# Moving weight folding into the mixing loop, and feed-forward's first step into attention's last steps

## The diff under test

The upward matrix is folded first, and only 14 of the 48 units stand in the prologue; mixing waits for eight. The others are issued at the end of mixing's steps 1 to 11, the path products of the downward table go to GpSimd in step 1, and GpSimd's splitting of the output and attention weights is spread over mixing's steps 2 to 5. The block products and the transposes of the folded matrices stand in attention's step 2, in eight pieces: TensorE to a PSUM bank, ScalarE out of it, and GpSimd splits the pieces in high and low parts at the end of four attention steps. The first two inputs are loaded early, and small weights are loaded over ScalarE's queue.

In attention's last steps stand the statistics, normalising and transposes of feed-forward's first step, four of its eight up products, three splits of the gelu's output and one down product. Its PSUM banks are shared between the transposes and the up products (two pairs that alternate). The text's tokens are feed-forward's last step but one.

```diff
-    for x, i in (("dn", 0), ("dn", 1), ("up", 0), ("dn", 2), ("up", 1), ("up", 2)):
+    for x, i in (("up", 0), ("dn", 0), ("dn", 1), ("dn", 2), ("up", 1), ("up", 2)):
...
+    def weights_piece(pe, i):
+        bank = FOLD_BANKS[i % 2]
+        wait_since(pe, k.piece_out, i - 1)
+        if i < 4:
...
+            for j in range(2):
+                last = through_block(pe, "dn", 2 * i + j, k.psum[:, bank, D * j:D * j + D])
+        else:
+            a, h = PIECES[i - 4]
+            for j in range(4):
+                last = pe.transpose(k.psum[:, bank, P * j:P * j + P], k.fold_up_last[:, 4 * h + j, P * a:P * a + P], k.ident[:])
+        last.then_inc(k.piece_ps, 1)
...
+    def leave_piece(act, i):
+        act.wait_ge(k.piece_ps, i + 1)
+        act.activation(whole_piece(i), k.psum[:, FOLD_BANKS[i % 2]], ACT.Copy).then_inc(k.piece_out, 1)
+    def split_piece(pool, i):
+        pool.wait_ge(k.piece_out, 8)
+        pool.tensor_scalar(piece(0, i), whole_piece(i), 1.0, 0.0, ALU.mult, ALU.add).then_inc(piece_hi, 1)
+        pool.wait_ge(piece_hi, i + 1)
+        pool.tensor_tensor(piece(1, i), whole_piece(i), piece(0, i).bitcast(F32), ALU.subtract).then_inc(k.piece_lo, 1)
...
     def sync(sp):
-        for x in ("dn", "up"):
+        k.load_x(sp, Batch(0))
+        for x in ("up", "dn"):
             sp.dma_start(coef[x][:], io[f"coef_{x}"]).then_inc(coef_in, 16)
+        sp.dma_start(table["up"], io["table_up"]).then_inc(table_in["up"], 16)
+        sp.dma_start(fold["up"][0][:], io["w_exp"].rearrange("(f p) c -> p f c", p=P)).then_inc(fold_in["up"], 16)
...
+EARLY_UNITS = 14
+UNITS = {1: (14, 22), 2: (22, 30)} | {3 + i: (30 + 2 * i, 32 + 2 * i) for i in range(9)}
+FOLDED_AT = 13
...
+            k.cross_units(act, units_of(turn))
...
+            k.fold_units(dve, units_of(turn))
+            if turn.is_step(TXT_AT - 2):
+                k.text_stats(dve)
...
     def tensor(pe):
-        pe.wait_ge(k.split_lo, 3)
+        pe.wait_ge(k.split_lo, 2)
         pe.wait_ge(k.zeroed, 3)
-        pe.wait_ge(k.dn_lo, 2)
+        pe.wait_ge(k.folded, 8)
+        pe.wait_ge(k.crossed, 8)
...
+            if turn.is_step(1):
+                k.paths_dn(pool)
+            if turn.is_step(2):
+                k.split_out()
+                k.split_att(0)
+            if turn.is_step(3):
+                k.split_att(1)
+                k.small_rows()
+            if turn.at in (4, 5):
+                k.split_att(turn.at - 2)
...
             if turn.is_step(2):
                 guard_mix(act)
+                for i in range(2):
+                    k.leave_piece(act, i)
                 act.wait_ge(s["v_txt_ps"], 1)
...
+                for i in range(2, 8):
+                    k.leave_piece(act, i)
...
+            if turn.is_step(BATCH + 2):
+                for c in range(2):
+                    k.feed_first["up"](pe, c)
...
-                    if starts(max_b) and i == 8:
+                    if starts(max_b) and i in PIECE_AT:
+                        k.weights_piece(pe, PIECE_AT.index(i))
+                    if starts(max_b) and i == 11:
                         project_b_v()
...
+                if 4 <= b.n < 8:
+                    for i in range(2):
+                        k.split_piece(pool, 2 * (b.n - 4) + i)
...
+PIECE_AT = (3, 4, 5, 6, 7, 8, 9, 10)
...
+EARLY_UP, EARLY_SPLIT, EARLY_DOWN = 4, 3, 1
...
-    XT, UB, YB = (0, 1), (4, 5), ((6, 7), (2, 3))
+    XU, YB = ((0, 1), (4, 5)), ((2, 3), (6, 7))
...
+    def is_txt(b):
+        return b.n == FF_STEPS - 2
...
-                if b.n == FF_STEPS - 1:
+                if is_txt(b):
```

More of the change, by code:

```diff
@@ L149, in build @@
         with ExitStack() as early:
+            k.fold_up_last = sb("fold_up_last", [P, 8, UP_COLS], F32, early)
+        with ExitStack() as early:
             k.table = {x: sb(f"table_{x}", [P, HID * D // P], F32, early) for x in ("up", "dn")}
@@ L256, in unit, with cross_units @@
     def unit(x, i, f):
-        return k.psum[:, f, 0:UP_COLS] if x == "up" and i == 0 else fold[x][i % 2][:, f, :]
+        if x == "up" and i in (0, LAST + 1):
+            return k.psum[:, f, 0:UP_COLS] if i == 0 else k.fold_up_last[:, f, :]
+        return fold[x][i % 2][:, f, :]
+    def cross_units(act, units):
+        for u in units:
+            (x, i, s), n, f = steps[u // 8], u // 8, u % 8
+            bit = 1 << (s - IN_BLOCK)
+            if x == "dn" and i == 0 and f == 0:
+                act.wait_ge(fold_in[x], 16)
+            if i:
+                act.wait_ge(folded, 8 * order[x, i - 1] + (f ^ bit) + 1)
+            elif x == "up":
+                act.wait_ge(block_ps["up"], (f ^ bit) + 1)
+            wait_since(act, folded, u + 1 - N_CROSS)
+            act.activation(cross[:, f % N_CROSS, 0:cols[x]], unit(x, i, f ^ bit), ACT.Copy,
+                           scale=coef[x][:, s - IN_BLOCK, f, 1:2]).then_inc(crossed, 1)
@@ new lines, in fold_units @@
+    def fold_units(dve, units):
+        for u in units:
+            (x, i, s), n, f = steps[u // 8], u // 8, u % 8
+            dve.wait_ge(crossed, 8 * n + (f | 1 if (x, i) == ("up", 0) else f) + 1)
+            if i:
+                dve.wait_ge(folded, 8 * order[x, i - 1] + f + 1)
+            elif x == "up":
+                dve.wait_ge(block_ps["up"], f + 1)
+            if (x, i) == ("up", LAST) and f == 0:
+                dve.wait_ge(block_ps["up"], 8)
+            dve.scalar_tensor_tensor(
+                out=unit(x, i + 1, f), in0=unit(x, i, f), scalar=coef[x][:, s - IN_BLOCK, f, 0:1],
+                in1=cross[:, f % N_CROSS, 0:cols[x]], op0=ALU.mult, op1=ALU.add).then_inc(folded, 1)
@@ new lines, in bias_gelu, with text_stats @@
+    def bias_gelu(dve):
+        dve.wait_ge(small_in, 64)
+        dve.wait_ge(folded, 48)
+        dve.tensor_tensor(k.b_gelu[:], k.fold_up_last[:, :, D], up_bias[:], ALU.add).then_inc(k.b_gelu_ready, 1)
+    def text_stats(dve):
+        dve.wait_ge(txt_in, 16)
+        for t in range(4):
+            dve.bn_stats(txt_stats[:, t], txt[:, t]).then_inc(stats_txt, 1)
+        dve.wait_ge(stats_txt, 4)
+        for t in range(4):
+            dve.bn_aggr(txt_mv[:, t], txt_stats[:, t]).then_inc(stats_txt, 1)
@@ new lines, in through_block @@
+    def through_block(pe, x, f, out):
+        at, n = stage_columns(IN_BLOCK - 1 if x == "up" else 0, x == "dn")
+        return pe.matmul(out, table[x][:, at + n * f:at + n * (f + 1)], fold[x][0 if x == "up" else (LAST + 1) % 2][:, f, :],
+                         start=True, stop=True)
+    def weights_piece(pe, i):
+        bank = FOLD_BANKS[i % 2]
+        wait_since(pe, k.piece_out, i - 1)
+        if i < 4:
+            if i == 0:
+                pe.wait_ge(path_steps["dn"], IN_BLOCK - 1)
+                pe.wait_ge(folded, 48)
+                pe.wait_ge(k.b_gelu_ready, 1)
+            for j in range(2):
[5 more added lines that the diff above has]
+        last.then_inc(k.piece_ps, 1)
@@ L279, in sync @@
+        sp.dma_start(table["dn"], io["table_dn"]).then_inc(table_in["dn"], 16)
+        sp.dma_start(raw_out[:], io["w_out"].rearrange("(a p) n -> p a n", p=P)).then_inc(out_in, 16)
+        sp.dma_start(k.rows[:], io["rows"].partition_broadcast(P)).then_inc(small_in, 16)
         sp.dma_start(raw_bqk[:], io["b_qk"]).then_inc(small_in, 16)
@@ L289, in scalar @@
     def scalar(act):
+        act.wait_ge(k.zeroed, 2)
+        for j in range(2):
+            act.dma_start(raw_tok[C * j:C * j + C, :, C * j:C * j + C], io["w_tok"].rearrange("w p n -> p w n")).then_inc(tok_in, 16)
+        for r in (0, LOW_ROW):
+            for v in range(2):
+                act.dma_start(raw_kv[r:r + 1, :].rearrange("o (a v b c) -> o v a b c", a=2, v=2, b=2)[:, v].rearrange("o a b c -> o a (b c)"),
+                              io["b_tok_rows"][1 + v:2 + v]).then_inc(tok_in, 16)
@@ L291, in scalar @@
+        act.dma_start(raw_bq[:], io["b_tok_q"]).then_inc(tok_in, 16)
         act.wait_ge(k.zeroed, 3)
         act.activation(warm[:], k.half_neg[:, 0:1], ACT.Exp)
+        k.mix_first["x_hi"](act)
         act.wait_ge(coef_in, 32)
[L294 to L308, removed]
@@ L347, in vector @@
         k.attend_masks(dve)
+        multiply_paths(dve, "up")
         dve.wait_ge(coef_in, 32)
[L349 to L385, removed]
@@ L387, in tensor @@
-    def tensor(pe):
-        def through_block(x, f):
-            at, n = stage_columns(IN_BLOCK - 1 if x == "up" else 0, x == "dn")
-            out = k.psum[:, f, 0:UP_COLS] if x == "up" else k.psum[:, f // 2, D * (f % 2):D * (f % 2) + D]
-            pe.matmul(out, table[x][:, at + n * f:at + n * (f + 1)], fold[x][0 if x == "up" else (LAST + 1) % 2][:, f, :],
-                      start=True, stop=True).then_inc(block_ps[x], 1)
+        fold_units(dve, range(8))
+        dve.wait_ge(ew_in, 32)
@@ L395, in tensor @@
+        dve.tensor_tensor(masked_ew[:], raw_ew[:], raw_mask[:].bitcast(U8), ALU.mult).then_inc(ew_masked, 1)
+        fold_units(dve, range(8, EARLY_UNITS))
+    def tensor(pe):
```

(189 more changed lines are left out.)

158 lines of the change are left out of this document (87 added, 71 removed).

## What the kernel has to compute

```python
def reference(x, txt, ...):
    # mixing, image tokens only
    q, k, v = proj(Wq_w, Wq_b), proj(Wk_w, Wk_b), proj(Wv_w, Wv_b)
    ew, ek = jnp.exp(w_bias * local_mask), jnp.exp(k)
    num = jnp.einsum('ts,nsd->ntd', ew, ek * v)
    den = jnp.einsum('ts,nsd->ntd', ew, ek)
    h = layernorm((sigmoid(q) * num / den) @ out_w + out_b + flatten(x)) * ln_g + ln_b
    # attention, 16 heads of 16 features, causal, 288 tokens
    h = jnp.concatenate([h, txt], axis=1)
    h = h + attention(layernorm(h))
    # feed-forward
    u = layernorm(h) @ W_exp + b_exp
    u = gelu(butterfly(u, up_weights, 1024) + up_bias, approximate=False)
    return h + butterfly(u, down_weights, 1024) @ W_con + b_con + down_bias
```

## The kernel as it stood

| | before |
|---|---|
| median of 3 runs | 818.54 us (816.07 to 818.59) |
| profiled execution, its time | 814.33 us |
| profiled execution, its span | 812.6 us |
| mean granted TensorE clock | 0.969 |
| TensorE, matmuls busy | 719.6 us (89%) |
| VectorE busy | 610.0 us (75%) |
| ScalarE busy | 408.4 us (50%) |
| GpSimd busy | 373.2 us (46%) |

### One profiled run, no edit

The page is one execution under the profiler, slowest core; times in us unless marked ns, Lnnn a source line. Parts: engine busy times, 40 slices in busy tenths (PEclk is TensorE's granted clock), DMA queues, the critical chain, the costliest instruction groups (busy, mean ns, idle before and its releaser), DMA issues.

```text
span 812.6 us, 18072 instructions
## 1 busy us (share of the span) xinstructions
PE 719.6 (89%) x6488; PEld 589.9 (73%) x6488; DVE 610.0 (75%) x2020; ACT 408.4 (50%) x809; POOL 373.2 (46%) x647
## 2 busy tenths in 40 slices
PE   2379999986899999999999999987899999999994
PEld 2268888876666667777767677764698889888884
DVE  7948989987799888888889888884456665656652
ACT  4723444343366776666666776655433333333321
POOL 3356999986165554444545554434322221022200
PEclk9789999997899999999999999999999999999998
DMA  7412222103533333332223333300000000000000
GB/s 250 149 52 65 67 66 65 41 25 90 147 84 87 95 97 97 91 89 69 80 71 88 96 97 97 91 15 3 1 1 27 27 27 27 27 1 27 27 27 26
DMA packets 49426, 53.02 MB, mean 65 GB/s; under 512 B 6049, under 2 KB 46905, under 8 KB 49337
## 3 DMA queue, kind: packets, MB, share of 16 engines
q1 hardware_dynamic: 49337, 51.87, 21.8%
HBM read 17.78 MB, written 5.24 MB: 28 GB/s over the span
## 4 chain that ended last, share of the span: by engine, by line
PE 57%; DVE 18%; POOL 9%; DMA 6%; issue 4%; ACT 4%; SPq 1%; DVEq 0%; POOLq 0%; ACTq 0%
PE psum L109 13%; PE psum L111 12%; PE psum L110 12%; PE psum L705 6%; DMA v_rep<-v_txt_dram 5%; POOL prob L1449 4%; DVE psum L1142 4%; PE psum L1242 3%; DVE ff_g_hi L1608 2%; POOL parts L965 2%; PE psum L1358 2%; DVE fold_dn L372 1%; ACT prob L1049 1%; DVE rec L614 1%; DVE nmax L1142 1%
## 5 line engine op out<-in xcount | busy, mean ns | idle before, releaser
L1449 POOL TENSOR_SCALAR_AFFINE_SELECT prob<-prob 128x256 f32<-128x256 f32 x256 | 98.6, 408 | 56.7 <-ACT prob L1049 55.3
L1049 ACT ACTIVATE prob<-psum 128x448 f32<-128x448 f32 x256 | 119.2, 547 | 8.1 <-PE psum L1348 7.6
L1582 ACT ACTIVATE ff_g<-psum,b_gelu 128x512 f32<-128x512 f32 x72 | 49.7, 690 | 130.4 <-PE psum L111 129.2
L1142 DVE CUSTOM_DVE_ANT_0 psum<-psum,mask_m 128x256 f32<-128x256 f32 x256 | 102.7, 464 | 3.1 <-PE psum L1313 3.1
L1608 DVE TENSOR_SCALAR ff_g_hi<-ff_g 128x512 fp32r<-128x512 f32 x72 | 44.4, 617 | 79.2 <-ACT ff_g L1582 79.2
L109 PE MATMUL psum<-w_dn_hi,ff_g_hi 128*128 128x256 f32 x288 | 81.5, 283 | 8.4 <-DVE ff_g_lo L1610 8.4
L965 POOL TENSOR_TENSOR parts<-rest,parts 128x576 bf16<-128x576 f32 x30 | 38.5, 1284 | 108.3 <-ACT parts L961 108.3
L110 PE MATMUL psum<-w_dn_lo,ff_g_hi 128*128 128x256 f32 x288 | 80.4, 279 | 0.0
L111 PE MATMUL psum<-w_dn_hi,ff_g_lo 128*128 128x256 f32 x288 | 80.2, 279 | 0.0
L1142 DVE DVE_READ_ACCUMULATOR2_ANT nmax<- 128x1 f32 x512 | 72.7, 142 | 0.0
L1548 POOL TENSOR_SCALAR ff_ve<-ff_mv 128x4 f32<-128x4 f32 x9 | 2.5, 280 | 151.8 <-DVE ff_mv L1514 151.7
(11 more groups left out here) (227 smaller groups left out, 2143.8 us busy)
## 6 DMA issues: line engine op xcount, KB each, us to landing
q_st<-parts SPq DMA_DIRECT2D x96, 144.0 KB, 2.6
k_st<-parts SPq DMA_DIRECT2D x96, 144.0 KB, 2.6
x_raw<-in_x SPq DMA_DIRECT2D x16, 256.0 KB, 2.6
xt_raw<-in_xt SPq DMA_DIRECT2D x16, 256.0 KB, 2.7
out_h<-ff_out SPq DMA_DIRECT2D x16, 256.0 KB, 2.5
v_rep<-v_txt_dram SPq DMA_DIRECT2D x16, 128.0 KB
fold_up<-in_w_exp SPq DMA_DIRECT2D x1, 1028.0 KB, 10.1
fold_dn<-in_w_con SPq DMA_DIRECT2D x1, 1024.0 KB, 5.6
```

What stands on the lines that cost most here:

```text
L1049: act.activation(prob[:, i % HSLOTS], k.psum[:, SCORE_BANKS[i % 3], 0:W_KT1 + S], ACT.Exp).then_inc(s["exp_done"], 1)
L1142: return dve.tensor_tensor_reduce(scores, scores, mask, -1.0, KEEP, ALU.add, ALU.min, out)
L1449: pool.affine_select(out=v, in_=v, compare_op=ALU.is_ge, fill=0.0, base=0, pattern=[[0, 2], [1, P]], channel_multiplier=-1).then_inc(s["se ...
```

## Measured

The edit saved 1.4% of the run time.

The kernel after takes 806.57 us (804.44 to 807.94, 4 runs) against 818.4 us before on the same chip: a ratio of 0.986, 95% interval 0.9831 to 0.9888. The forecast was 799 us with a range of 785 to 811. The profiled executions lie closer together than the medians: spans of 812.6 and 805.1 us, 7.5 us apart, since the profiled one before (814.33 us by its own time) was quicker than all four timed ones (816.07 to 818.59).

What follows compares the result with a forecast made beforehand. Full mixing steps were taken to have no room, with TensorE, GpSimd and VectorE nearly full at about 7.8 us a step. Terms 13 - 7 + 9 + 5 = 20 us off 818.5 gave 799 us, range 785 to 811.

Steps and rivals of the forecast that it cites:

- 13 us for the front: Prologue and mixing: mixing starts before all folding is done, 29 us earlier; about 13 us net after what is given back.
- a cost of 7 us in attention: Attention: block products, transposes and evacuations in the second step cost 5 us, sixteen mostly hidden GpSimd operations 2 us.
- 9 us for the overlap: Attention's end and feed-forward's start: four early up products and one down product fill TensorE's holes, 9 us gained.
- 5 us at the end: End of the span: two large stores last instead of the text's sixteen small ones, ending 5 us sooner.
- mixing start at 21 us: Prologue: only the first eight fold units must precede TensorE, so it starts near 21 us, 29 us earlier than 49.97.
- 10 us for units in later steps: Mixing's full steps: two fold units a step over nine steps give back some 10 us.
- 1 for the text's statistics: Charge against the earlier mixing start: the text's statistics give back 1 us.
- 5 for the filling steps: Mixing's steps that fill the pipeline: sixteen fold units and GpSimd's splits give back 5 us.
- 630 ns: Folding on VectorE: the cost charged for each fold unit.

## Afterwards

### Why the time fell by 12 us and not by 20

**Outcome and main cause.** The kernel fell from 818.4 to 806.57 us. In the profiled pair (812.6 and 805.1 us) two things pay: mixing ends 7.15 us earlier, since it no longer waits for the whole folding, and the span ends 4.75 us after the last pair of additions instead of 10.23, since two large stores stand last instead of sixteen small ones. With the text's order alone the kernel before fell to 0.9937 of its time, and its last stage to 4.76 us. With that order and the moved folding it fell to 0.9895 (0.9863 to 0.9928). The third part, feed-forward's first step inside attention's end, paid nearly nothing: with it the ratio was 0.986 (0.9831 to 0.9888), and its stage took 98.88 us instead of 99.46. Of the forecast's four terms, 13 us for the front, a cost of 7 us in attention, 9 us for the overlap and 5 us at the end, the front and the overlap came out some 14 us short; attention cost 3.45 us, and the end was right. That the time still lay within the forecast's range of 785 to 811 us owes something to luck: attention's cost had been set 3.5 us too high, and the medians fell 4 us more than the profiled pair.

**The front: one step misread.** The forecast let mixing start at 21 us, 29 us earlier than before, and gave back 10 us for units in later steps, 1 for the text's statistics and 5 for the filling steps: 13 us net. It does start at 20.79 us. But the 49.97 us that stood for the old start is the second batch's projection, and the first batch's began at 43.22. So the start came 22.4 us earlier and not 29: this is the term that failed. What was given back came out nearly as charged. From mixing's first matmul to its first denominator the kernel takes 18.82 us (20.79 to 39.61) instead of 15.10 (43.22 to 58.32), 3.7 us more; from the first to the 15th denominator 119.64 instead of 108.09, 11.5 us more. Net it was 7.2 us.

**What slows the units.** Fold units had been charged at 630 ns, a mean over the prologue, where eight of 24 ran with GpSimd quiet. In the filling steps eight took 9.04 us with GpSimd's path products beside them, and with the path products moved away the same eight took 3.28. All 48 units took 31.2 us against 23.2 before. The Trainium skill, GPSIMD Engine Reference, section Key points, says that GpSimd shares its SBUF interfaces with VectorE, and that VectorE instructions with two SBUF inputs contend; the trace agrees: units with both tensors in SBUF went from 0.41 to 1.13 us each, while of the units with one in PSUM two took 0.88 us with GpSimd at work beside them and four took 1.75 us with GpSimd idle.

**No cheap cure in mixing.** With all this GpSimd work behind the last unit, sixteen units took 7.77 us and mixing ran 10.9 us ahead, but the four steps that received the splits took 9.7 to 11.2 us instead of 7.8, and mixing ended within 1 us of the kernel after. In full steps before the change GpSimd was busy 38.32 of 40 us and VectorE 35.45: added work of either lengthened the steps in both places that were tried.

**The overlap: the step that failed most.** The forecast put four up products and one down product into TensorE's idle time for 9 us; the stage gained 0.6 us, less than its scatter. The holes were there, but so was the last batch's serial path: scores, exponentials, context, transposes, output. In TensorE's order two up products stood ahead of its scores: ScalarE waited 7.14 us for them, where it waited 3.04 without the early work. A table load and a gelu stood ahead of its last context. So the batch's last addition came at 584.72 us instead of 579.84, 3.4 us of it lost in this stage, and the early start was given back. With the same early work behind the last batch's own work at each place, that wait was 2.80 us and the stage 94.12 us: 4.8 us less than as written. A rival was that early work only takes the place of other idle time wherever it stands, because the second step's statistics wait for attention's end; then the stage would have stayed near 98.5 us. At 94.12 us it lies 3.6 us under the lowest of the seven other profiles, though that is one profile of one kernel. Feed-forward's first gelus also waited behind a normalising, and TensorE stopped 2.02 us at 591 us, with a granted clock of 0.66 (the lower of 1.2 and 2.4 GHz for most of it) from 594 to 599 us; with that normalising later the stops were 1.21 and 2.01 us and the stage 98.27 us, no real gain.

**A switch of function has a price there.** The Trainium skill, ScalarE: Activation LUTs, section What ACT_TABLE_LOAD costs, states about 1283 ns for the load itself and counts a drain on top; for the load the trace agrees with 1.28 us, which stood ahead of the last context here.

**Attention and the end.** Seven us had been charged for the pieces in attention. The pair shows 3.45; averaged over two kernels without and six with them, attention to the 13th batch took 340.6 and 342.8 us, so about 2 us, which is within the scatter of one profile. The end had been given 5 us and brought 5.48: sixteen issues took 7.31 us of the queue, two take 0.91.

**What stays open.** The medians differ by 4 us more than the profiled pair, and no trace covers it. On the two other chips the kernel before took 814.91 and 814.76 us, close to the 814.33 us of its profiled execution.

### What to carry to other kernels

Before filling an engine's idle time, ask what else waits in that engine's order: here early work gained only behind the critical batch's own work, and ahead of it moved the idle time. Before counting a gain from an earlier start, find the same batch in both traces: a row of the chain that ended last need not be the first of its kind, and here it was the second batch's. Work spread over full steps is not free, and the price of a unit changes with the neighbours that it has. Sixteen small stores at the end of a kernel cost more than two large ones.

### What was not expected of the hardware

A VectorE operation on two SBUF tensors of 128x256 fp32 takes 0.41 us with GpSimd quiet (eight in 3.28 us) and up to 1.13 us on average beside GpSimd's tensor operations (eight in 9.04 us), and the loss moves with GpSimd's work: 8.63 us in the next step once the first was quiet. Sixteen small stores cost 7.31 us in issuing alone, about 0.46 us each (7.31 / 16). Profiles of kernels with identical mixing code ended mixing at 171.14 and 168.74 us, so 2.4 us in one profile are no result.
